# Three moves in a quantum-tower kernel: the second half measured in two parts, weighted sums over 256 columns, and one store behind the next weight loads

**Profiler page.** The page is one execution under the profiler, slowest core; times in us unless marked ns, Lnnn a source line. Parts: engine busy times, 40 slices in busy tenths (PEclk is TensorE's granted clock), DMA queues, the critical chain, the costliest instruction groups (busy, mean ns, idle before and its releaser), DMA issues. The chain is left out here.

```text
span 3147.2 us, 39115 instructions
## 1 busy us (share of the span) xinstructions
PE 2994.3 (95%) x15288; PEld 2462.2 (78%) x15288; DVE 1302.7 (41%) x1780; ACT 1071.2 (34%) x1503; POOL 1045.5 (33%) x499
## 2 busy tenths in 40 slices
PE   8999999999899999999979999969999989999887
PEld 7787788878678778888768888858888878887765
DVE  2104343200110434420056666552443337999842
ACT  2112233211211223222133323232333336788831
POOL 4444444443444444444333333243343400000000
PEclk9999999999899999999989999989999989999998
DMA  4232223343323322333330110032544352333520
GB/s 168 97 105 95 94 93 120 119 154 107 126 99 100 100 93 92 117 118 114 112 135 29 42 42 30 2 110 89 199 166 159 139 187 94 120 108 116 196 67 14
DMA packets 131968, 335.62 MB, mean 107 GB/s; under 512 B 16130, under 2 KB 66306, under 8 KB 120580
## 3 DMA queue, kind: packets, MB, share of 16 engines
q1 hardware_dynamic: 121828, 283.51, 26.3%
q0 software_dynamic: 10016, 50.40, 4.7%
HBM read 264.14 MB, written 69.73 MB: 106 GB/s over the span
## 5 line engine op out<-in xcount | busy, mean ns | idle before, releaser
L244 POOL TENSOR_TENSOR w_lo<-raw,w_hi 128x1024 fp32r<-128x1024 f32 x272 | 658.5, 2421 | 890.4 <-ACT w_hi L208 890.4
L208 ACT ACTIVATE w_hi<-raw 128x1024 fp32r<-128x1024 f32 x272 | 288.6, 1061 | 1162.2 <-PE acc L279 1131.5
L277 PE MATMUL acc<-w_hi,a_hi 128*128 128x512 f32 x1152 | 457.4, 397 | 35.0 <-DVE a_lo L306 24.3
L278 PE MATMUL acc<-w_lo,a_hi 128*128 128x512 f32 x1152 | 450.7, 391 | 0.0
L279 PE MATMUL acc<-w_hi,a_lo 128*128 128x512 f32 x1152 | 450.7, 391 | 0.0
L277 PEld LDWEIGHTS acc<-w_hi,a_hi 128*128 128x128 f32 x1152 | 217.6, 189 | 90.9 <-issue 24.8
L279 PEld LDWEIGHTS acc<-w_hi,a_lo 128*128 128x128 f32 x1152 | 217.5, 189 | 46.5
L278 PEld LDWEIGHTS acc<-w_lo,a_hi 128*128 128x128 f32 x1152 | 217.8, 189 | 43.4
L575 PE MATMUL qk_acc<-s_hi,qk_hi 128*128 128x512 f32 x512 | 205.5, 401 | 23.3 <-POOL s_lo L542 19.8
L277 PE MATMUL acc<-b_hi,w_hi 128*128 128x512 f32 x512 | 203.1, 397 | 1.8 <-DVE hid_i L353 1.8
L277 PE MATMUL acc<-a_hi,w_hi 128*128 128x512 f32 x512 | 200.0, 391 | 3.5 <-POOL w_lo L244 3.5
(11 more groups left out here) (283 smaller groups left out, 6457.5 us busy)
## 6 DMA issues: line engine op xcount, KB each, us to landing
raw<-enc_w SPq DMA_DIRECT2D x272, 512.0 KB, 3.5
s_raw<-s_t SPq DMA_DIRECT2D x32, 1024.0 KB, 7.5
a_t<-a_out SPq DMA_DIRECT2D x64, 512.0 KB, 4.6
a_in_sb_shared<-a_t POOLq DMA_DIRECT2D x32, 1024.0 KB, 5.1
late_w<-piece SPq DMA_DIRECT2D x18, 512.0 KB, 5.2
hid_r<-x_t SPq DMA_DIRECT2D x8, 1024.0 KB, 9.8
s_t<-hid_r SPq DMA_DIRECT2D x32, 256.0 KB, 3.6
s_t<-hid_i SPq DMA_DIRECT2D x32, 256.0 KB, 3.8
```

What stands on the lines that cost most here:

```text
L208: act.activation(w_hi[:, u % 2], raw[:, u % 2], ACT.Copy).then_inc(w_hi_done, 1)
L244: pool.tensor_tensor(w_lo[:, u % 2], raw[:, u % 2], w_hi[:, u % 2], ALU.subtract).then_inc(raw_free, 1)
L277: pe.matmul(acc[t][:, :], s_hi, m_hi, start=(k == 0), stop=False)
L278: pe.matmul(acc[t][:, :], s_hi, m_lo, start=False, stop=False)
```

**Timings so far.**

| what | before |
|---|---|
| median time | 3141.7 us |
| profiled execution, its time and its span | 3148.88 us, 3147.2 us |
| granted TensorE clock, mean of the span | 0.974 |
| TensorE busy | 2994.3 us (95%) |
| VectorE, ScalarE, GpSimd busy | 1302.7, 1071.2, 1045.5 us |
| TensorE busy, 600 to 800 us (border of the halves in it) | 183.25 of 200 us, clock 0.96 |
| TensorE busy, 2200 to 2500 us (values) | 298.32 of 300 us, clock 1.00 |
| TensorE busy, 2900 to 3000 us (last tile) | 80.71 of 100 us, clock 0.91 |
| TensorE busy, 3100 to 3147 us (last layers) | 34.30 of 47 us, clock 0.82 |

**Task.**

```python
def tower(x, strength, ...):                          # B=1024 rows, D=512, N=4, 8 heads
    enc = lambda W1, b1, g, be, W2, b2: (gelu(ln(x @ W1.T + b1, g, be)) @ W2.T + b2).reshape(B, N, D)
    sr, si = enc(er_...), enc(ei_...)                 # the encoder, real and imaginary
    qr, qi, kr, ki, vr, vi = heads(...)               # 8 heads of 64
    w = softmax(sqrt(ar**2 + ai**2 + 1e-8) * HD**-0.5)
    out_r = einsum('bhnm,bhmd->bhnd', w, vr)          # the weighted sums
    out_i = einsum('bhnm,bhmd->bhnd', w, vi)
    attn_r, attn_i = out_r @ Wo_r.T + bo_r, out_i @ Wo_i.T + bo_i
    R, I = ...                                        # a rotation by int_Wr, int_Wi
    f = cos(phase(R, I)) * strength
    sup_r, sup_i = einsum('bijd,bjd->bd', f, R), einsum('bijd,bjd->bd', f, I)   # then / norm
    mr = sup_r @ meas_Mr.T - sup_i @ meas_Mi.T        # the measurement
    mi = sup_r @ meas_Mi.T + sup_i @ meas_Mr.T
    amp = sqrt(mr**2 + mi**2)
    return gelu(ln(amp @ post_W.T + post_b, post_g, post_be))
z = tower(...)
h = relu(concat([z, r_x], 1) @ W_top1 + b_top1)
y = relu(h @ W_top2 + b_top2) @ W_top3
```

**Change tried.** The store of the second encoder's last chunk of a half moves behind the first two weight loads of the next half (and, for the last half, behind the loop). The weighted sums of a head take one matmul over the hi and lo weights side by side (256 columns, two partial results) and one of 128 columns added to the second; six banks take pairs of heads in turn, and VectorE adds the two partial results. In the final stage three tiles of the second half (384 columns) are measured ahead of the first half's post layer, the last tile alone behind it with its 128 rows as the stationary operand and all 512 outputs as columns; its amplitudes are transposed back. Buffers, the loads of the late weights, and the order of the last layers follow suit.

```diff
@@ encoder, SyncE @@
                             if u == 1 and kind == TOP:
...
+                                with sp.If(half > 0):
+                                    sp.wait_ge(acc_free, half * (4 * CHUNKS) + 4)
+                                    store_s(sp, 1, NHALF - 2, 3)
...
-                sp.wait_ge(acc_free, half * (4 * CHUNKS) + 4 * CHUNKS + 4)
-                store_s(sp, 1, half, 3)
+            sp.wait_ge(acc_free, NHALF * (4 * CHUNKS) + 4)
+            store_s(sp, 1, NHALF - 1, 3)
@@ values, TensorE @@
-                    pe.matmul(out, x_hi, y_hi, start=True, stop=False)
-                    pe.matmul(out, x_hi, y_lo, start=False, stop=False)
-                    mm = pe.matmul(out, x_lo, y_hi, start=False, stop=True)
-                mm.then_inc(pv_done, 1)
+                    pe.matmul(out, x_hi, blk[:, :, g % 2, h, :], start=True, stop=False)
+                    mm = pe.matmul(out[:, 1, :], x_lo, blk[:, 0, g % 2, h, :], start=False, stop=True)
+                    if h % 2 == 1:
+                        mm.then_inc(pv_done, 1)
@@ values, VectorE @@
-                for i in range(2):
-                    dve.wait_ge(oc_hi_out, (c - 1) * 2 + i + 1)
-                    dve.tensor_tensor(heads(oc_lo, i, g), pv_acc[i][:, :].rearrange("p (h n b) -> p h n b", h=4, n=N),
-                                      heads(oc_hi, i, g).bitcast(F32), ALU.subtract).then_inc(oc_lo_out, 1)
+                for i in range(PAIRS):
+                    lo = heads(oc_lo, i, g)
+                    dve.wait_ge(oc_hi_out, pair_count(tile, g, i))
+                    dve.tensor_tensor(lo, parts(g, i)[0], heads(oc_hi, i, g).bitcast(F32), ALU.subtract).then_inc(oc_rest, 1)
+                    if i % 2 == 1:
+                        for i_ in (i - 1, i):
+                            lo = heads(oc_lo, i_, g)
+                            dve.wait_ge(oc_rest, pair_count(tile, g, i_))
+                            dve.tensor_tensor(lo, parts(g, i_)[1], lo.bitcast(F32), ALU.add).then_inc(oc_lo_out, 1)
@@ final stage, TensorE (unit 8 is the last tile of the second half) @@
-            for j in range(DK):
-                measure(0, j)
-                if j == 1:
-                    turn_sup(LAST - 1)
-            post(0, range(2))
+            for u in range(DK):
+                measure(u)
+                if u == 1:
+                    turn_sup(LAST - 1)
+            for u in range(DK, 2 * DK):
+                measure(u)
             turn_sup(LAST)
-            post(0, range(2, TPH))
-            for j in range(DK):
-                measure(1, j)
-                if j in (1, 2):
-                    turn_post(0, range(j * 2 - 2, j * 2))
+            post(0)
+            measure(LAST_U)
+            turn_post(0, range(2))
+            post(1, range(2))
+            turn_post(0, range(2, DK))
+            post(1, range(2, 3))
+            turn_amp()
             top(0)
-            post(1)
+            post(1, range(3, TPH))
             turn_top(0)
+            turn_post(1)
             last_layers(0)
-            turn_post(1)
             top(1)
             turn_top(1)
             last_layers(1)
@@ measure @@
-                if u == 0:
-                    pe.wait_ge(r_out, UNITS_ALL + 2)
-                    pe.wait_ge(i_out, UNITS_ALL)
-                if u >= 2:
+                if u < 2:
+                    pe.wait_ge(r_out, UNITS_ALL + u + 1)
+                    pe.wait_ge(i_out, UNITS_ALL + u - 1)
+                else:
                     pe.wait_ge(b_out, u - 1)
@@ final stage, ScalarE and VectorE: where the amplitudes stand beside the last tile's work @@
-    AMP_AT = (2, 3, 6, 7)
+    AMP_AT = (1, 2, 5, 6, 8)
@@ final stage, ScalarE, the end @@
-            for half in range(NHALF):
-                if half > 0:
-                    gelu(half)
-                top_high(half)
-                last_layers(half)
+            for step in range(3):
+                amplitude(LAST_U, step)
+            gelu(0)
+            last_amp_high()
+            top_high(0)
+            gelu(1)
+            last_layers(0)
+            top_high(1)
+            last_layers(1)
```

More of the change, by code:

```diff
@@ L746, in o_count, with pair_count, bank, parts @@
         return (tile * DK + j) * 2 + t + 1
+    def pair_count(tile, g, i):
+        return (tile * GROUPS + g) * PAIRS + i + 1
+    def bank(g, i):
+        return sum_banks[(g * PAIRS + i) % len(sum_banks)]
+    def parts(g, i):
+        return [bank(g, i)[:, c * 2 * P:(c + 1) * 2 * P].rearrange("p (h n b) -> p h n b", h=2, n=N) for c in range(2)]
     def heads(x, i, g):
-        return x[:, i * 4:(i + 1) * 4, :].rearrange("p h (n b) -> p h n b", n=N)[:, :, :, g * G:(g + 1) * G]
+        return x[:, i * 2:(i + 1) * 2, :].rearrange("p h (n b) -> p h n b", n=N)[:, :, :, g * G:(g + 1) * G]
     def order(values, weigh, split, project, late=lambda: None):
@@ L896, in values @@
                 if pv_count(tile, g) > 2:
-                    act.wait_ge(pv_done, pv_count(tile, g) - 2)
+                    act.wait_ge(pv_done, PAIRS * (pv_count(tile, g) - 2))
                 act.activation(val_hi[:, g % 2, :, t, :], v_acc[t][:, :].rearrange("p (h f) -> p h f", h=HEADS), ACT.Copy
@@ L947, in spread @@
                 if pv_count(tile, g) > 2:
-                    pool.wait_ge(pv_done, pv_count(tile, g) - 2)
-                for blk, cell in ((blk_hi, wc_hi), (blk_lo, wc_lo)):
+                    pool.wait_ge(pv_done, PAIRS * (pv_count(tile, g) - 2))
+                for c, cell in ((0, wc_hi), (1, wc_lo)):
                     x = cell[:, tile % 2, :, g * HEADS:(g + 1) * HEADS].bitcast(F32).rearrange("p n h -> p h n")
-                    ins = pool.tensor_tensor(blk[:, g % 2].rearrange("p h (n b) -> p h n b", n=N),
+                    ins = pool.tensor_tensor(blk[:, c, g % 2].rearrange("p h (n b) -> p h n b", n=N),
                                              x.unsqueeze(3).broadcast_to([P, HEADS, N, G]),
@@ L1025, in project @@
             def project(tile):
+                pe.wait_ge(oc_lo_out, pair_count(tile, GROUPS - 1, PAIRS - 1))
                 if tile == 0:
                     bias()
-                pe.wait_ge(oc_lo_out, pv_count(tile, GROUPS - 1) * 2)
                 for j in range(DK):
@@ L1071, in weigh @@
             def weigh(tile, g):
-                c = pv_count(tile, g)
-                for i in range(2):
-                    dve.wait_ge(oc_hi_out, (c - 1) * 2 + i + 1)
-                    dve.tensor_tensor(heads(oc_lo, i, g), pv_acc[i][:, :].rearrange("p (h n b) -> p h n b", h=4, n=N),
-                                      heads(oc_hi, i, g).bitcast(F32), ALU.subtract).then_inc(oc_lo_out, 1)
+                for i in range(PAIRS):
+                    lo = heads(oc_lo, i, g)
[6 more added lines that the diff above has]
+                            dve.tensor_tensor(lo, parts(g, i_)[1], lo.bitcast(F32), ALU.add).then_inc(oc_lo_out, 1)
             def project(tile):
@@ L1154, in final_stage @@
     meas_hi, meas_lo = [sb(f"meas_{x}", [P, DK, 2, DK, P], F32R) for x in ("hi", "lo")]
-    post_hi, post_lo, top1_hi, top1_lo = [sb(x, [P, DK, D], F32R) for x in
-                                          ("post_hi", "post_lo", "top1_hi", "top1_lo")]
+    sup1 = [sb(f"sup1_{x}", [P, 2, DK, HALF], F32R) for x in ("hi", "lo")]
     top2_hi, top2_lo = [sb(f"top2_{x}", [P, DK, D2], F32R) for x in ("hi", "lo")]
@@ L1168, in final_stage @@
     y_row = sb("y_row", [1, NHALF, HALF])
-    sup_hi, sup_lo = int_w0[:, 0], int_w0[:, 1]
+    amp1_lo = sb("amp1_lo", [P, DK, HALF], F32R)
+    sups = [[int_w0[:, 0], int_w0[:, 1]], sup1]
+    post_hi, post_lo, top1_hi, top1_lo = [int_w0[:, i, r] for i in range(2) for r in range(2)]
+    amps = [[amp_hi, amp_lo], [turned_sup[:, :, :, :, :].rearrange("p c r k b -> p (c r k b)")
+                               .rearrange("p (k f) -> p k f", k=DK), amp1_lo]]
     z_hi, z_lo = [a_in_sb[:, i].rearrange("p c r f -> p (c r) f") for i in range(2)]
@@ L1208, in final_stage @@
     TURN = {("z", 0): 0, ("h", 0): 4, ("z", 1): 8, ("h", 1): 12}
-    AMP_AT = (2, 3, 6, 7)
-    ROW = {("post", 0): 0, ("top", 0): 4, ("post", 1): 8, ("top", 1): 12}
+    THREE = (TPH - 1) * P
+    LAST_U = 2 * DK
+    AMP_AT = (1, 2, 5, 6, 8)
+    ROW = {}
+    for kind_, half_, ts_ in (("post", 0, range(TPH)), ("post", 1, range(TPH - 1)), ("top", 0, range(TPH)),
+                              ("post", 1, range(TPH - 1, TPH)), ("top", 1, range(TPH))):
+        for t_ in ts_:
+            ROW[kind_, half_, t_] = len(ROW)
+    TOP0 = ROW["top", 0, TPH - 1] + 1
     def rows(half, t):
@@ L1232, in z_col, with sup_place, width, order @@
         return half_s[:, tile, i * N + j:i * N + j + 1]
-    def half_sup(part):
-        return part[:, :, :, (TPH - 1) * P:TPH * P]
-    def order(unit, begin, cosine, turn_sup, sine, end, sums, beside):
+    def sup_place(c, tile):
+        return sups[1][c][:, :, :, (tile - TPH) * P:(tile - TPH + 1) * P]
+    def width(u):
```

(194 more changed lines are left out.)

63 lines of the change are left out of this document (35 added, 28 removed).

**Forecast.** TensorE was taken to bound the kernel; 11 us at the border of the halves, 26 in the weighted sums and 32 at the end sum to 69, so 3141.7 - 69 = 3073 us, range 3050 to 3102.

**After the run.** The edit saved 1.4% of the run time.

The changed kernel takes 3098.89 us (median of 4 runs, 3097.36 to 3099.61), against 3141.92 us before: the ratio is 0.9859 with a 95% interval of 0.9846 to 0.9872, or 43 us less. That is faster, as forecast, but 43 us of the forecast 69.

What follows compares the result with a forecast made beforehand.

Steps and rivals of the forecast that it cites:

- The sums: Weighted sums: weight loads set the pace; each of 32 groups loses 8 of 24 matmuls, saving 30 us, 26 us net.
- VectorE's eight operations for two: Weighted sums: VectorE has eight short operations a group for two; some show where the projection follows at once, leaving 26 of 30 us.
- The store: Border of the halves: VectorE can start at once, about 9.6 us, plus 1 to 2 us less slow start of TensorE; 11 us.
- The measurement: Kernel's end: three second-half tiles fill TensorE's idle 7.2 and 15.9 us, 23 us lessened by new waits, plus 10 later; 32 us.
- The 10 us of the last layers: Last layers: idle of 6.5 and 6.4 us at clock 0.74 shrinks as the second GELU no longer waits behind first-half layers; 10 us.
- The way to slower: Weighted sums: eight VectorE operations at 0.64 us exposed in every group lose 125 us against 69 + 4 won; 3193 us, chance 0.05.

**Why the prediction was right in direction and 26 us too low.**

The main cause of the measured 43 us is the measurement of the second half in two parts, with the new order of the last layers: alone it made the kernel 27.3 us faster (3141.75 to 3114.42 us). The weighted sums over 256 columns alone gave 8.9 us and the moved store alone 4.8 us. The forecast sum was 32 + 26 + 11 = 69 us.

**The sums, forecast 26 us, measured 8.9 (interval 6 to 14): the step that failed.** The forecast said that weight loads pace these short matmuls, that dropping 8 of 24 in each of 32 groups saves 8 x 0.117 x 32 = 30 us of TensorE, and that VectorE's eight operations for two take back 4. The mechanism of the loads was right: with the second matmul of each head widened to 256 columns as well, the kernel took 3098.95 us, no more than the changed kernel's 3098.89. The saving was put a little too large (0.34 to 0.24 us a head, about 25 us). The term that was mis-sized is VectorE's: put at 4 us, it is 18.2 by the run with VectorE's four adds of each group left out, which took 3080.66 us. The eight operations on 256 columns stand 0.33 us apart, 2.6 us a group, against 1.3 us for the two on 512 columns; they read twice as many partial results. In a steady tile they stack up behind two splits of the next tile's input, 2.3 us each: VectorE's timeline in the changed kernel (start, length, instruction) ends its last add of a tile at about 2236.6 us, where TensorE had wanted to project at 2235.7.

```profile
2225.44 2.29 DVE L1074 TENSOR_TENSOR s_lo<-s_raw,a_in_sb_shared 128x2048 fp32r<-128x2048 f32 x1 [1.11 <-ACT a_in_sb_shared L899]
...
2228.25 2.28 DVE L1074 TENSOR_TENSOR s_lo<-s_raw,a_in_sb_shared 128x2048 fp32r<-128x2048 f32 x1
2230.45 0.28 DVE L1083 TENSOR_TENSOR wc_lo<-w_cells,wc_hi 128x128 fp32r<-128x128 f32 x1
...
2236.21 0.42 DVE L1100 TENSOR_TENSOR oc_lo<-wo_acc0i,oc_lo 128x256 fp32r<-128x256 f32 x1
```

That costs 0.95 us ahead of seven projections and 3.07 ahead of the last one. Without the adds, TensorE waited 11.5 us less in this stage and was busy 6.1 us less, most of that at a lower clock. Up to 1.9 us of the waiting may not be theirs: a wait of 5.65 us in the first tile is 3.74 without the adds, but also 3.75 in the run with the widened matmul, which has them. So the adds took back most of what the matmuls gave: 8.9 us of the sums alone and these 18.2 make 27, near the 25 us that the matmuls save.

**The store, forecast 11 us, measured 4.8 (3 to 9).** The forecast took VectorE's whole idle time of 9.6 us at the border of the halves and 1 to 2 us of TensorE's slow start behind it. The direction and the cause (weight loads held behind a store) were right. What failed is that VectorE could start at once: it still idles 2.45 us. The first part of its input was ready at 780.2 us, long before, but VectorE's sequencer ran the branch that closes the loop over the halves at 784.01 us and its next instruction only at 786.95. TensorE's pause fell from 13.3 to 4.9 us, and the matmuls at 0.63 us behind it fell from 12 to 8, by estimate 0.8 us (0.43 us apart instead of 0.23): together 9.2 us. The traces bear that out up to the values, which start 7 to 12 us earlier in the kernels with the moved store. The timed runs show 3 to 9 us and scatter (3131 to 3139 us); why their medians show less than the traces is open.

**The measurement, forecast 32 us, measured 27.3 (23 to 34).** Filling the two pauses of TensorE beside the last tile's vector work with three tiles of the second half was right, and the interval holds the forecast. The 23.0 us of the two pauses fell to 6.1, a gain of 17, where the forecast counted 23 less new waits and took off 1; the new wait is one of 4.4 us, for ScalarE to read out an accumulator of an earlier unit while it still works on the last tile. The 10 us of the last layers came nearly as said: from the end of the second half's post layer to the end of the kernel, 61.7 us became 52.0, about half of it idle time of TensorE and half a higher clock (mean 0.78 to 0.87).

**The way to slower** (all eight operations at 0.64 us, exposed in every group) did not come: they took 0.33 us each and ran beside the matmuls, save for the waits above.

The Trainium skill's page "TensorE: Matmul & The Clock Gate", section "Back-to-back issue gap", says that the spacing of matmuls in a real stream is set by the weight load and the matmul together. The runs agree, and give the number for this kernel's fp32 parts: 0.11 to 0.12 us for each 128 x 128 load, with up to 256 columns hidden in it.

**What to carry to other kernels.**

Where a matmul is short enough for its weight load to set the pace, count loads and not columns: putting two moving operands side by side under one load is worth a load each. But a partial result that another engine must add later is work on that engine's busiest moment, so lay its operations out along one period, with everything else it does there, before taking the saving as time. And price a long new wait of TensorE with the matmuls at a lower clock behind it: leaving the adds out took 11.5 us of waiting away and 6.1 us of busy time with it, though the single waits of 0.95 us, behind the first tile, left the clock at 1.00.

**What the runs showed of the hardware.**

- 128 more columns in a matmul of 128 cost nothing that the runs show: 256 matmuls were doubled in width and the time moved from 3098.89 to 3098.95 us.
- The branch that closes VectorE's loop over the halves was followed by 2.9 to 3.1 us without an instruction of its sequencer, in all seven traces (784.01 to 786.95 us in the changed kernel, 786.27 to 789.32 before).
- VectorE's split of the output weights in the first tile took 10.18 us in the changed kernel and 6.75 before, for the same eight operations. In the changed kernel the three that started while GpSimd ran an operation of its own (2.0 to 2.4 us) took 2.44 us each, and the other five 0.68; before, one took 2.48. The line's view in the changed kernel (minimum, median and maximum in ns):

```profile
L1070 DVE TENSOR_TENSOR wo_lo<-a_out,wo_hi x8: 679/680/2447, 2086.3 to 2094.1; 128x512 fp32r<-128x512 f32 x8
```

The Trainium skill's page "SBUF — State Buffer", section "Who interferes with whom", says that VectorE and GpSimd share one pair of ports as an exclusive lock. The long operations agree with it; no run here took GpSimd's work away to show it.
